# Graph layer on one core: edge lists by bitonic sorts and run gathers instead of ranks and single scatters

**Profile.** How to read it: one execution, slowest core, us unless ns; L and a number is a source line. 1 busy time by engine, 2 the same in 40 slices (tenths; PEclk the granted TensorE clock), 3 DMA queues, 4 the chain that set the end, 5 groups by cost and what they waited for, 6 DMA issues and landing times.

```text
span 4400.6 us, 57818 instructions
## 1 busy us (share of the span) xinstructions
PE 2479.6 (56%) x9759; PEld 1704.6 (39%) x9760; DVE 2411.8 (55%) x6769; ACT 1005.3 (23%) x2748; POOL 2230.7 (51%) x2434
## 2 busy tenths in 40 slices
PE   1266663266662770577777667776662374518881
PEld 1255552255551220244444434444441131316661
DVE  7755558855554001587877777877774103410005
ACT  1000001000000110455555455555551010002220
POOL 6177774177773344455555555555553441044440
PEclk6555555555555675555556675556665555559995
DMA  1000000000004112355555555555556212012222
GB/s 45 11 2 2 2 2 1 14 2 2 2 2 136 40 37 38 96 138 136 136 135 135 131 138 136 135 137 136 136 133 221 84 32 70 23 34 65 91 92 92
DMA packets 296924, 330.13 MB, mean 75 GB/s; under 512 B 187610, under 2 KB 242446, under 8 KB 294214
## 3 DMA queue, kind: packets, MB, share of 16 engines
q0 software_dynamic: 103296, 244.56, 20.9%
q1 hardware_dynamic: 193606, 85.35, 7.5%
HBM read 293.62 MB, written 47.65 MB: 78 GB/s over the span
## 4 chain that ended last, share of the span: by engine, by line
PE 20%; issue 14%; DVE 13%; DMA 8%; DVEq 6%; POOL 5%; ACT 2%; POOLq 1%; ACTq 1%; SPq 0%
PE bank L976 8%; DMA rows_g<-rows_in,idx_in 3%; PE bank L929 2%; DVE arena L1405 2%; DVE arena L1408 2%; DVE arena L1427 2%; PE bank L967 2%; DMA arena<-kv,arena 1%; PE bank L1061 1%; PE bank L1052 1%; POOL acc L650 1%; DMA rows_g<-agg_rows,idx_in 1%; PE bank L927 1%; POOL qs_rows L619 1%; PE bank L1000 1%
## 5 line engine op out<-in xcount | busy, mean ns | idle before, releaser
L628 POOL DMA_INDIRECT arena<-kv,arena x896 | 870.7, 972 | 723.3 <-DVE arena L1427 413.3
L976 PE MATMUL bank<-arena,con 128*128 128x260 f32 x1776 | 769.4, 606 | 469.7 <-DVE arena L1427 392.1
L561 POOL DMA_INDIRECT ell<-arena x800 | 792.6, 991 | 302.2 <-issue 221.5
L976 PEld LDWEIGHTS bank<-arena,con 128*128 128x128 f32 x1776 | 509.2, 300 | 740.4 <-issue 382.5
L882 PE MATMUL bank<-acc,arena 128*128 (+1 forms) x1600 | 379.7, 390 | 380.6 <-DVE arena L1154 380.6
L882 PEld LDWEIGHTS bank<-acc,arena 128*128 128x128 f32 x1600 | 356.4, 328 | 433.1 <-issue 425.0
L967 PE MATMUL bank<-arena 40*128 40x384 f32 x476 | 299.2, 770 | 14.9 <-DVE arena L1376 14.6
L1405 DVE TENSOR_TENSOR arena<-arena 128x896 f32<-128x896 f32 x222 | 250.5, 1128 | 74.3 <-DVE arena L1400 69.0
L1408 DVE TENSOR_REDUCE arena<-arena 128x16 f32<-128x896 f32 x222 | 241.4, 1087 | 27.0
L1651 DVE TENSOR_SCALAR rows_o<-bank,arena 128x256 f32<-128x256 f32 x60 | 29.0, 483 | 399.0 <-PE bank L1061 369.4
L1427 DVE TENSOR_TENSOR arena<-arena 128x896 f32<-128x896 f32 x223 | 247.0, 1108 | 0.4 <-DVE acc L1393 0.4
(11 more groups left out here) (290 smaller groups left out, 4543.2 us busy)
## 6 DMA issues: line engine op xcount, KB each, us to landing
arena<-in_ew_dram SPq DMA_DIRECT2D x16, 1026.0 KB, 5.0
arena<-kv,arena POOLq DMA_INDIRECT x896, 3.3
ell<-arena POOLq DMA_INDIRECT x800, 2.1
arena<-in_Wa_dram SPq DMA_DIRECT2D x4, 2432.0 KB, 22.0
acc_rows<-acc SPq DMA_DIRECT2D x1, 6500.0 KB, 22.7
arena<-picked SPq DMA_DIRECT2D x2, 3200.0 KB, 16.5
arena<-in_Wk_dram SPq DMA_DIRECT2D x2, 1824.0 KB
arena<-in_Wv_dram SPq DMA_DIRECT2D x2, 1824.0 KB
```

The costliest lines, as they stand in the source:

```text
L561: pool.indirect_dma_start(out=ell, out_offset=bass.IndirectOffsetOnAxis(ap=slot[:, b, c:c + 1], axis=0), in_=stage[:, b, c, :], in_offset= ...
L628: pool.indirect_dma_start(out=rows[:, j * C + c, :], out_offset=None, in_=kv, in_offset=bass.IndirectOffsetOnAxis(ap=idx[j][:, c:c + 1], a ...
L976: last = pe.matmul(bank[b][:, 0:PVW], ident, pv[b][:, c, :], start=(c == 0), stop=(c == C - 1))
```

**Starting point.**

- measured time, median (three runs): 4407.79 us (4405.02 to 4409.8)
- profiled execution, time and span: 4402.52 us, 4400.6 us
- busy: PE, DVE, POOL, ACT: 2479.6, 2411.8, 2230.7, 1005.3 us
- indirect DMAs that fill `ell`: 800 of 128 records
- granted TensorE clock, mean: 0.594

**Task.**

```python
# src, dst: (50000,) int32 in 0..3124, edges sorted by dst; edge_attr: (50000, 5)
x0 = layernorm(x)
K, Q, V = (typed_linear(x0, W, b, node_type) for W, b in ((Wk, bk), (Wq, bq), (Wv, bv)))
e0, e1, e2 = (cos(log(edge_attr[:, k] + 1)[:, None] * w_time + b_time) for k in range(3))
att, v = edge_msgs(K[src], Q[dst], V[src], e1, e2)      # direction 1: segments by dst
att_i, v_i = edge_msgs(K[dst], Q[src], V[dst], e2, e1)  # direction 2: segments by src
att, att_i = seg_softmax(att, dst, n), seg_softmax(att_i, src, n)
agg = (segment_sum(concat([v * att, e0]), dst, n) + segment_sum(concat([v_i * att_i, e0]), src, n))
x = x + layernorm(typed_linear(concat([agg, agg]), Wa, ba, node_type) + x0) * gamma + beta
x = x + ffn(layernorm(x))                               # top 2 of 16 experts
```

**Patch.** The per-column one-hots, scans, ranks and scatters are gone. Each edge becomes one 32-bit word (node id above, edge number or other node's id below), read as a float and sorted among the 512 columns by 128 partitions by a bitonic network of 16 levels, 136 compare stages. A stage is a minimum and a maximum on DVE over 128x256; a level's directions are made by a multiplication with signs. Stages that reach across partitions run on the transposed array (four PE transposes and an ACT copy to go, and the same to return, for each level above 9).

The first direction's sort carries only the edge number. POOL then fetches the records in sorted order by 392 indirect gathers of 128 records. The second direction's sort carries its three logarithms along: a mask by is_gt, ACT sets one half of 128x768 aside, and DVE moves by two predicated copies per stage. ACT makes step functions (Sign) of the ids and PE sums them into cumulative histograms, which give degrees and first positions. 50 small scatters put each node's start and length in block order; both sorted arrays go to DRAM; for each block one indirect DMA per 32 edges fetches a run of consecutive records per node, DVE masks what lies past the end in four instructions, and SyncE stores each chunk to `ell`, whose layout now has a partition's slots side by side. The rest is unchanged but for the load of list windows from the new layout.

```diff
-HG = 20
+SC = 512
+SG = 10
+SLOTS = 392
+RUN = 32
+RUNS = 4
+LEVELS = 16
+KEY_BITS = 0x30000000
+PAD_KEY = 1.9999998807907104
 C = 4
 BLOCKS = 2 * TILES
 WIN = 8
 WCOL = WIN * C
-GMAX = -(-(2 * EDGES // C + BLOCKS + 4 * WIN) // 16) * 16
-UNITS = EC // 4
+GMAX = -(-(2 * EDGES // C + BLOCKS + 8 * WIN) // 16) * 16
...
+        raw_rows = nc.dram_tensor("raw_rows", [P * EC, PAY], F32, kind="Internal").ap()
+        csr = [nc.dram_tensor(f"csr{l}", [SLOTS * P + RUN, PAY], F32, kind="Internal").ap() for l in range(2)]
+        span_rows = nc.dram_tensor("span_rows", [BLOCKS * P, 4], I32, kind="Internal").ap()
...
+            for i in range(4):
+                at = slice(i * SHARE, (i + 1) * SHARE)
+                sp.wait_ge(s_rg[i], 16 * SHARE)
+                sp.dma_start(csr[0][0:SLOTS * P, :].rearrange("(n p) w -> p n w", p=P)[:, at, :],
+                             sorted_rows[0][:, at, :]).then_inc(S["s_csr"], 16)
...
+            for b in range(BLOCKS):
+                lo, hi = chunk_range(sp, b)
+                count = chunk_count(sp, b)
+                done = sp.snap(runs, min_val=0, max_val=GMAX)
+                chunks_in = sp.snap(stored[b % RUNS], min_val=0, max_val=GMAX)
+                sp.reg_mov(at_chunk, 0)
+                with sp.Fori(lo, hi, 1) as g:
+                    k = sp.snap(at_chunk, min_val=0, max_val=GMAX)
+                    sp.wait_ge(S["s_masked"], done + k // (RUN // C) + 1)
+                    sp.dma_start(ell[:, bass.ds(sp.snap(g * (C * PAY)), C * PAY)],
+                                 run_buf[b % RUNS].rearrange("p c w -> p (c w)")
+                                 [:, bass.ds(sp.snap((k % (RUN // C)) * (C * PAY), min_val=0, max_val=(RUN - C) * PAY),
+                                             C * PAY)])\
+                        .then_inc(s_rs[b % RUNS], 16)
+                    sp.reg_mov(at_chunk, k + 1)
...
+            for n in range(SLOTS):
+                pool.indirect_dma_start(
+                    out=sorted_rows[0][:, n, :], out_offset=None, in_=raw_rows,
+                    in_offset=bass.IndirectOffsetOnAxis(ap=edge_i[:, columns(n):columns(n) + 1], axis=0),
+                    bounds_check=P * EC - 1, oob_is_err=False).then_inc(s_rg[n // SHARE], 16)
...
+                for t in range(TILES):
+                    pool.indirect_dma_start(
+                        out=span_rows, out_offset=bass.IndirectOffsetOnAxis(ap=order_i[:, l * TILES + t:l * TILES + t + 1], axis=0),
+                        in_=span[:, l, t, :].bitcast(I32), in_offset=None).then_inc(S["s_spand"], 16)
...
-                with pool.Fori(0, UNITS // 2, 1) as i:
-                    for b in range(2):
-                        pool.wait_ge(S["s_slot"], 2 * i + b + 1 + l * UNITS)
-                        issue()
-                        for c in range(4):
-                            pool.indirect_dma_start(
-                                out=ell, out_offset=bass.IndirectOffsetOnAxis(ap=slot[:, b, c:c + 1], axis=0),
-                                in_=stage[:, b, c, :], in_offset=None, bounds_check=GMAX * C * P - 1,
-                                oob_is_err=False).then_inc(s_sc[b], 16)
...
+                with pool.Fori(0, (count + RUN // C - 1) // (RUN // C), 1) as k:
+                    pool.wait_ge(s_rs[b % RUNS], 16 * (chunks_in + k * (RUN // C)) + 16)
+                    issue()
+                    pool.indirect_dma_start(
+                        out=run_buf[b % RUNS].rearrange("p c w -> p (c w)"), out_offset=None, in_=csr[b // TILES],
+                        in_offset=bass.IndirectOffsetOnAxis(ap=spans_i[:, b, 0:1], axis=0)).then_inc(s_rg[b % RUNS], 16)
...
+            def step(b, c, l, col):
+                return act.activation(steps[:, b, c, 0:P + 1], iota_wide, ACT.Sign, bias=nlo[:, l, col])
...
+            def evened(to, n):
+
+                act.wait_ge(S["s_turn"], n)
+                act.copy(to, bank[0][:, 0:SC]).then_inc(S["s_even"], 1)
...
+            def carried_even(to, n):
+                act.wait_ge(S["s_turn"], 15 + 2 * n)
+                for w in range(3):
+                    act.copy(to[:, w, :], bank[1 + w][:, 0:SC]).then_inc(S["s_even"], 1)
...
+            def set_aside(at, stage, j, evens):
+
+                if stage:
+                    act.wait_ge(S["s_moved"], 2 * stage)
+                if evens:
+                    act.wait_ge(S["s_even"], 14 + 4 * evens)
+                act.copy(aside.rearrange("p w (n s) -> p w n s", s=1 << j), halves3(at, j)[0]).then_inc(S["s_aside"], 1)
+                if stage < STEP3:
+                    if stage < 2:
+                        act.wait_ge(S["s_hist"], HIST0)
+                    else:
+                        act.wait_ge(S["s_hist"], HIST0 + stage - 1)
+                    for c in range(min(3, EC - 3 * stage)):
+                        last = step(stage % 2, c, 1, slice(3 * stage + c, 3 * stage + c + 1))
+                    last.then_inc(S["s_steps"], 1)
...
+            def hist(n, b, l, cols, first=False, final=False):
+
+                pe.wait_ge(S["s_steps"], n + 1)
+                for c, col in enumerate(cols):
+                    last = pe.matmul(bank[6 + l][0:TILES, 0:P + 1], flat(hi_hot[:, l, col, :]), steps[:, b, c, 0:P + 1],
+                                     start=(first and c == 0), stop=(final and c == len(cols) - 1))
+                last.then_inc(S["s_hist"], 1)
...
+            def key_turn(v, marks):
+
+                pe.wait_ge(S["s_key"], marks)
+                for b in range(4):
+                    last = pe.transpose(bank[0][:, b * P:(b + 1) * P], v[:, b * P:(b + 1) * P], ident)
+                last.then_inc(S["s_turn"], 1)
...
+            def carried_turn(v, stages):
+
+                pe.wait_ge(S["s_moved"], 2 * stages)
+                for w in range(3):
+                    for b in range(4):
+                        last = pe.transpose(bank[1 + w][:, b * P:(b + 1) * P], v[:, w, b * P:(b + 1) * P], ident)
+                last.then_inc(S["s_turn"], 1)
...
+            def flip(l, level, cur):
+
+                sc.wait()
+                v, to = keys[l][cur], keys[l][1 - cur]
+                if level < 9:
+                    dve.wait_ge(S["s_pat"], 17)
+                    sc.mark(dve.tensor_tensor(to, v, signs[:, level - 1, :], ALU.mult))
+                elif level == 9:
+                    sc.mark(dve.scalar_tensor_tensor(to, v, sign_p[:, 0:1], signs[:, 8, :], ALU.mult, ALU.mult))
+                else:
+                    sc.mark(dve.tensor_scalar(to, v, sign_p[:, level - 9:level - 8], None, ALU.mult))
+
+            def compare(l, j, cur):
+
+                a, b = halves(keys[l][cur], j)
+                low, high = halves(keys[l][1 - cur], j)
+                sc.mark(dve.tensor_tensor(low, a, b, ALU.min))
+                sc.mark(dve.tensor_tensor(high, a, b, ALU.max))
...
+            cur = 0
+            for level in range(1, LEVELS + 1):
+                flip(0, level, cur)
+                cur = 1 - cur
+                if level > 9:
+                    dve.wait_ge(S["s_even"], 2 * level - 19)
+                    cur = 1 - cur
+                    for j in range(level - 1, 8, -1):
+                        sc.wait()
+                        compare(0, j - 9, cur)
+                        cur = 1 - cur
+                    dve.wait_ge(S["s_even"], 2 * level - 18)
+                    cur = 1 - cur
+                for j in range(min(level, 9) - 1, -1, -1):
+                    sc.wait()
+                    compare(0, j, cur)
+                    cur = 1 - cur
+            dve.wait_ge(S["s_turn"], 15)
+            dve.tensor_scalar(edge_i, bank[0][:, 0:SC].bitcast(I32), 0xFFFF, None, ALU.bitwise_and).then_inc(S["s_edge"], 1)
...
+            def picked(l, stage, j, cur):
+
+                a, b = halves(keys[l][cur], j)
+                low, high = halves(keys[l][1 - cur], j)
+                if stage > 1:
+                    dve.wait_ge(S["s_moved"], 2 * stage - 2)
+                sc.mark(dve.tensor_tensor(mask_of(stage).rearrange("p (n s) -> p n s", s=1 << j), a, b, ALU.is_gt))
+                sc.mark(dve.tensor_tensor(low, a, b, ALU.min))
+                sc.mark(dve.tensor_tensor(high, a, b, ALU.max))
+
+            def move(stage, j, at):
+
+                a, b = halves3(at, j)
+                shape = [P, 3, SC >> (j + 1), 1 << j]
+                mask = mask_of(stage).rearrange("p (n s) -> p n s", s=1 << j).unsqueeze(1).to_broadcast(shape)
+                dve.wait_ge(S["s_aside"], stage + 1)
+                if stage:
+                    dve.wait_ge(S["s_moved"], 2 * stage)
+                dve.copy_predicated(a, mask, b).then_inc(S["s_moved"], 1)
+                dve.wait_ge(S["s_moved"], 2 * stage + 1)
+                dve.copy_predicated(b, mask, aside.rearrange("p w (n s) -> p w n s", s=1 << j)).then_inc(S["s_moved"], 1)
...
-                with dve.Fori(0, TILES, 1) as t:
```

(270 more changed lines are left out.)

225 lines of the change are left out of this document (97 added, 128 removed).

**Forecast.** It took the list stage, paced by POOL's scatters until the weights load at 1373.50 us, as the bound. Sorts ending near 265 and 860 us, 115 us more, then stores to 1205 us: about 170 us sooner, 4240 us (4090 to 4420).

**After the run.** Slower: a run takes 0.88% more time than it did.

The changed kernel took 4446.49 us (median of four runs, 4440.66 to 4450.23) against 4407.18 us (median of four) for the kernel before. The ratio is 1.0088, 95% interval 1.007 to 1.0105: 39 us slower, or 0.9%, where 170 us faster was forecast. The profiled execution has a span of 4442.8 us.

What follows compares the result with a forecast made beforehand.

Steps and rivals of the forecast that it cites:

- 223 stores from SyncE at an estimated 1 us each: End of the list stage: masked run gathers stored chunk by chunk by SyncE, at 1 us a store, ending near 1205 us.
- The first sort ends near 265 us: List stage: sort from near 65 us, 136 stages at 0.8 us, 110 us; with flips, transposes, ACT wait some 200 us.
- The second sort, some 595 us: List stage, after the first sort: stages of about 3.5 us, 480 us, plus 14 transposes, ending near 860 us.
- 14 trips through the transposes at 7 us: Second sort: 14 transposes of keys and words at some 7 us each, on top of 480 us of stages.
- its stated range: Second sort: each predicated copy of 768 elements was taken to last 0.95 to 1.5 us.
- The reason given for the range: Second sort's copies: an operand in PSUM had made a 475-element operation take 1.03 instead of 0.65 us.
- The gathers hide behind the second sort: List stage, POOL: 392 gathers at the old scatters' pace take 500 us, end near 765 us, hidden by the sort.
- The rival: Predicated copies hold up POOL's 392 gathers: 1100 us or more, kernel near 4700 us; no own chance, slower overall 0.19.
- 115 us for degrees, classes and spans: List stage after the second sort: degrees, classes and 50 span scatters, half of them exposed, add 115 us.
- What this stage gains reaches the end: After the list stage: lists done about 170 us sooner shorten the kernel; attention, projections and experts stay as they are.

**Why the prediction was wrong.**

The forecast was 4240 us (4090 to 4420), 170 us below the kernel before; the measured time was 4446.49 us, 39 us above it. **The main cause: the last step of the list stage, 222 small stores of chunks that SyncE issues one by one, was priced at 1 us a store, 223 us, and took 377 us.** SyncE starts the stores of one block 1.20 us apart and needs 3.2 us from a block's last store to the next block's first. It waited only 8.6 us for data in all this. With the odd blocks' stores issued by ScalarE instead, which idled there, and the same transfers and buffers, the phase took 213 us and the kernel 4281.7 us, 2.9% faster than the kernel before. With six run buffers instead of four and SyncE alone the time stayed: 4441.7 us.

Point by point:

- *"223 stores from SyncE at an estimated 1 us each."* This is the step that failed, by 154 us. Two things were left out of it. A store is a DMA instruction of 0.34 us and a chain of register arithmetic and a branch in a loop whose bounds, buffer offset and wait are all computed, which comes to 1.20 us. And each of the 50 blocks begins with three values loaded from SBUF (0.27 us each) and bookkeeping, 2.0 us on top of the ordinary step. The mean is 369/221 = 1.67 us a store. In the kernel before SyncE was not on the path: POOL itself sent each 128 records, one set every 1.28 us.
- The Trainium skill ("DMA: Bandwidth & Descriptors", Issuing engines are not separate DMA queues) says that issuing from several engines saves only the sequencer's time to initiate a DMA, "which is usually small relative to the DMA itself". The mechanism agrees with the trace: this time is what the second issuer saved, 164 us. The sizes differ here, since a store of 10 KB was issued every 1.67 us and landed 1.6 us after its issue (median; 2.7 us at most).
- *The first sort ends near 265 us.* It ended at 278 us. A stage of two operations took 0.80 us, as priced. The wait for ScalarE's 400 step functions, 0.39 us each, was one gap of 67.8 us on DVE.
- *The second sort, some 595 us.* It took 630 us, 35 us more. The terms given for it, 480 us of stages and 14 trips through the transposes at 7 us, make only 578, so 17 of the 595 us had no term. A stage took 4.2 us on average instead of 3.5, some 88 us in all, because a predicated copy took 1.50 us on average, the top of its stated range, and not the 1.2 us in the middle; nearly half of the copies (126 of 272) took 1.86 us, beyond the range. A trip took 4.5 us instead of 7, some 36 us less in all. That the whole missed by only 35 us is luck: errors of both signs offset. The reason given for the range was wrong too: with the mask in SBUF instead of PSUM a copy still took 1.51 us. What goes with its length is the run of adjacent elements that a stage moves.
- *The gathers hide behind the second sort, and if the predicated copies held POOL up, the kernel would end near 4700 us.* They hid: 392 gathers at 1.02 us each, over at 797 us, 112 us ahead of the sort. The rival did not come about in this kernel.
- *115 us for degrees, classes and spans.* It took 116 us, 909 to 1025.
- *What this stage gains reaches the end; attention, the projections and the experts stay as they are.* Nearly. With two issuers the weights loaded 135 us sooner than in the kernel before, and the kernel was 127 us faster. The profiled executions of the changed kernel and the one before lie 42 us apart: 28.5 us come from the list stage, 3 us from the stretch between the weights' load and the first gather of attention, and 10 us from attention, which took 1558.1 us from its first to its last gather before and 1568.2 us after. Three variants of the changed kernel (two issuers, six buffers, mask in SBUF) took 1568.2, 1570.2 and 1568.8 us there, so these 10 us are real. Some 3.5 us of them have come by the middle one of the 896 gathers. TensorE's granted clock does not explain them: its mean over that stage, between the levels of 1.2 and 2.4 GHz, was higher than before (0.67 against 0.61 of full speed). What makes them was not tried and stays open: the lists now have another layout, other load shapes and, in the second direction, another order of edges within a node.

The sum: 13 us in the first sort, 35 in the second, 1 after it and 154 in the stores make some 204 us with rounding, which turn a stage whose priced terms add up to 1198 us (the forecast said 1205) into one that ended at 1402, where the old one ended at 1373.5.

**What to carry to other kernels.**

When a change replaces heavy instructions by many small DMAs with computed addresses, price the queue that issues them: instructions per DMA, and per block around it, not a round figure. In the profile such a queue looks like idleness: no engine busy, DMA at a tenth, and upstream engines that wait for each other's buffers. The queue that itself waits for nothing is the one to relieve. Here a second issuer did it (164 us) and two more buffers did not; fewer, larger transfers would be the other way, and were not tried.

**What the runs showed of the hardware.**

The predicated copy's time follows the innermost run of its operands (how many adjacent elements its access pattern takes at a time), not the place of its mask. These are the timeline's rows for the same 128x768 copy, at runs of one element and of 128:

```profile
405.05 1.85 DVE L1430 COPY_PREDICATED arena<-bank,arena 128x768 f32<-128x768 int32 x1
...
409.91 1.03 DVE L1430 COPY_PREDICATED arena<-bank,arena 128x768 f32<-128x768 int32 x1
```

By stage it took 1.86 us at runs of 1, 2 and 4 elements, 1.44 at 8, 1.20 at 16, 1.12 at 32, 1.08 at 64, 1.04 at 128 and 1.02 at 256. The minimum and maximum beside it took 0.42 us at every run.

Where that copy's mask lies decides whether it holds POOL up. With the mask in PSUM the gathers took 1.02 us, with it in SBUF 1.30 us on average; the mask-making comparison wrote to SBUF too in that run. The length of the stretched ones goes with the copies: each of the 183 gathers that took more than 1.25 us ended 0.7 to 0.8 us after the end of a copy (1.28 us where 0.60 us of the copy was left at its start, 1.60 where 0.92 was, 2.40 where 1.72 was), while the 20 that started within 0.03 us of a copy's start took 1.00 us. In the changed kernel, mask in PSUM, 88 gathers ran wholly beside one copy, at 1.00 us. The timeline of the kernel with the mask in SBUF:

```profile
406.55 1.87 DVE L1433 COPY_PREDICATED arena<-arena 128x768 f32<-128x768 int32 x1
407.50 1.60 POOL L656 DMA_INDIRECT arena<-raw_rows,arena  x1 [0.30 <-issue]
```

In the changed kernel long DVE operations whose inputs all lie in SBUF do the same to POOL. Two of 10.6 us (128x10000, one-hots) had one indirect DMA beside each:

```profile
40.52 21.06 DVE L1339 TENSOR_TENSOR acc<-con,arena 128x10000 bf16<-128x10000 f32 x2
40.92 11.04 POOL L645 DMA_INDIRECT order<-row_i,place_i  x1 [0.30 <-issue]
52.26 10.17 POOL L645 DMA_INDIRECT order<-row_i,place_i  x1 [0.30 <-issue]
```

The Trainium skill ("SBUF — State Buffer", SBUF: two separate sides) says that DVE and GpSimd share a port pair as an exclusive lock, also for a DVE operation with two SBUF inputs against a GpSimd operation that reads SBUF. These rows agree with it: the indirect DMA waited for the end of the DVE operation, and beside a copy only where its mask lay in SBUF too and the copy had started first.
